# A graph layer with LayerNorm: attributes loaded transposed, running counts on VectorE, mask rows through DRAM, node variances on ScalarE, another order at the start

### What is the reference?

```python
# x [10000, 512], src and dst [5000] (dst sorted), edge_attr_128 [5000, 128], all float32 / int32
def ref(x, edge_rbf, We1, be1, We2, be2, Wn1, bn1, Wn2, bn2, edge_index):
    row, col = (edge_index[0], edge_index[1])          # src, dst
    edge_feature = silu(edge_rbf @ We1 + be1) @ We2 + be2
    msg = edge_feature * x[col]
    agg = segment_sum(msg, row, num_segments=10000)
    return x + (silu(agg @ Wn1 + bn1) @ Wn2 + bn2)
out = layernorm(x + ref(x, edge_attr_128, ...), axis=-1)
```

### What does the change do?

1. The attributes come from the host transposed (128 x 5000, edges in the kernel's tile order), as do `be1` and `bn1`, so `turn_attr` and the bias transposes on TensorE go.
2. The running places of the sort: TensorE now only counts each tile (`counts`), and VectorE adds the running sum (`add_counts`), in place of `places` with its broadcast matmuls and a ScalarE copy.
3. The mask rows are no longer made by TensorE and copied by ScalarE (`mask_of`, `copy_mask`): one transpose, one small store to DRAM, and one broadcast load a block. The transposed messages now rotate through 3 banks instead of 2.
4. In the second half the variances of all four tiles of a block come from ScalarE squares (two tiles before), and `bn_stats` stays for two tiles of the last block.
5. 9 base units lie in the first half and 11 in the second (11 and 9 before), every 3 ticks and every 2.9 ticks (2.5 and 3.5). In the first half a unit's rows lie 4 to a partition.
6. At the start: other DMA order, 12 matmuls without use before the first layer, `edge_hots`, `all_counts` and the sort's slots one to five ticks later; scattering starts 3 ticks later.

```diff
-    EARLY_UNITS = 11
-    LOAD_TICK = [5 + 5 * u // 2 if u < EARLY_UNITS else HALF_TIME + 1 + 7 * (u - EARLY_UNITS) // 2
+    EARLY_UNITS = 9
+    LOAD_TICK = [5 + 3 * u if u < EARLY_UNITS else HALF_TIME + 1 + 29 * (u - EARLY_UNITS) // 10
...
-            return max(0, min(tick, 2 * (tick - 5)))
+            return max(0, min(tick, 2 * (tick - 8)))
...
         def sort_slot(m, j):
-            if (m, j) == (1, 0):
-                return 0
-            n = 2 * m - 1 if j == 1 else 2 * m if j == J - 1 else -1
-            return n if 0 < n <= ROUNDS else None
+            n, rest = divmod(tick_of(m, j) - 6, 2)
+            return n if rest == 0 and 0 <= n <= ROUNDS else None
...
+            def load_mask(m):
+                if m >= 2:
+                    sp.wait_ge(s["scan_done"], C * (m - 1))
+                sp.dma_start(mask[:, m % 2, 0:width(m)],
+                             same_rows[m * M:m * M + width(m)].rearrange("(o h) -> o h", o=1).broadcast_to([P, width(m)])
+                             ).then_inc(mask_in[m % 2], 16)
...
+            sp.wait_ge(s["same_T_ready"], 1)
+            sp.dma_start(same_rows[:].rearrange("(t p) -> t p", p=P), same_T[:, :]).then_inc(s["same_out"], 16)
+            sp.wait_ge(s["same_out"], 16)
+            load_mask(0)
             for b in range(4):
                 sp.wait_ge(msg_out[b], messages_out(b))
             load_msgs(0)
+            load_mask(1)
...
-            def turn_attr(m):
-                pe.wait_ge(attr_in[m % 2], 16 * (m // 2 + 1))
-                need(pe, "h_silu", C * m - 1)
-                for j in range(J):
-                    mm = pe.transpose(y_bank[5 * m % 2][:, RP * j:RP * j + RP], attr[:, m % 2, j, :],
-                                      ident[0:RP, 0:RP])
-                mm.then_inc(s["attr_T_mm"], 1)
...
-            def places(n):
...
-                pe.matmul(bank, ident_r[:, :],
-                          start_of[:, (n - 1) % 3, J - 1, :].unsqueeze(1).broadcast_to([HI, J, P]),
-                          start=True, stop=False)
                 for k in range(J):
-                    mm = pe.matmul(bank[:, k:J, :], is_hi[:, J * n + k, :],
-                                   is_lo[:, J * n + k, :].unsqueeze(1).broadcast_to([RP, J - k, P]),
-                                   start=False, stop=(k == J - 1))
-                mm.then_inc(s["places_mm"], 1)
+                    mm = pe.matmul(bank[:, k, :], is_hi[:, J * n + k, :], is_lo[:, J * n + k, :], start=True, stop=True)
+                mm.then_inc(s["counts_mm"], 1)
...
-            def mask_of(m):
-                need(pe, "mask_copied", m)
-                for j in range(J):
-                    n = edge_rows(m, j)
-                    mm = pe.matmul(s_bank[2][:, P * j:P * j + n],
-                                   same_as_before[:, J * m + j:J * m + j + 1].broadcast_to([P, P]),
-                                   ident_bf[:, 0:n], start=True, stop=True)
-                mm.then_inc(s["mask_mm"], 1)
...
+            def add_counts(n):
...
+                for k in range(J):
+                    before = start_of[:, n % 3, k - 1, :] if k else start_of[:, (n - 1) % 3, J - 1, :]
+                    need(dve, "start_of_ready", J * n + k)
+                    nc.vector.tensor_tensor(start_of[:, n % 3, k, :], bank[:, k, :], before.bitcast(F32), ALU.add
+                                            ).then_inc(s["start_of_ready"], 1)
...
-            def square_out(m):
-                act.wait_ge(s["out_mean"], m + 1)
-                need(act, "out_square", 2 * m)
-                for j in range(2):
+            def square_out(m, half):
+                act.wait_ge(s["out_mean"], 2 * m + half + 1)
+                need(act, "out_square", J * m + 2 * half)
+                for j in range(2 * half, 2 * half + 2):
...
             pe.wait_ge(s["pool_const"], 8)
-            turn_attr(0)
-            pe.wait_ge(s["bias_in"], 32)
-            for n in range(2):
-                pe.transpose(s_bank[0][:, C * n:C * n + C], bias_raw[:, n, :], ident[0:C, 0:C]).then_inc(s["bias_mm"], 1)
-            pe.wait_ge(s["we_lo"], 1)
+            for _ in range(12):
+                pe.matmul(s_bank[0][:, 0:P], ident[:, :], ident[:, :], start=True, stop=True)
+            pe.wait_ge(s["we_hi"], 1)
             for c in range(C):
                 layer1(0, c)
```

More of the change, by code:

```diff
@@ L16, with gnn_kernel @@
 FAR = 16384
-def gnn_kernel(nc, x, src, dst, edge_attr, we1, be1, we2, be2, wn1, bn1, wn2, bn2, out):
+def gnn_kernel(nc, x, src, dst, attr_T, we1, be1, we2, be2, wn1, bn1, wn2, bn2, out):
     N, H = x.shape
-    E, R = edge_attr.shape
+    R, E = attr_T.shape
     assert R == P and H == 4 * P and N < FAR
@@ L158, in gnn_kernel @@
         base_in = [sem(f"base_in{b}") for b in range(RING)]
+        mask_in = [sem(f"mask_in{b}") for b in range(2)]
         first_in = [sem(f"first_in{c}") for c in range(C)]
@@ L277, in base_step @@
                         sp.wait_ge(s["wn2_low"], C)
[L278 to L282, removed]
+                    if u < PLAIN:
+                        sp.dma_start(base[:, u % RING, :, :], x[u * M:u * M + M, :].rearrange("(p k) h -> p k h", k=J)
+                                     ).then_inc(base_in[u % RING], 16)
+                    full = 0 if u < PLAIN else sum(unit_rows(u, k) == P for k in range(J))
+                    if full:
+                        sp.dma_start(base[:, u % RING, 0:full, :],
+                                     x[u * M:u * M + full * P, :].rearrange("(k p) h -> p k h", p=P)
+                                     ).then_inc(base_in[u % RING], 16)
+                    if 0 < full < J:
                         sp.dma_start(base[0:unit_rows(u, full), u % RING, full, :], x[u * M + full * P:N, :]
@@ L356, in _ @@
             gather_dst(0, range(1))
-            for c in range(2, C):
-                pool.wait_ge(we2_in[c], 16)
-                nc.gpsimd.tensor_copy(we2_hi[:, c, :], we2_raw[:, c, :]).then_inc(s["we_hi_pool"], 1)
+            pool.wait_ge(we2_in[2], 16)
+            nc.gpsimd.tensor_copy(we2_hi[:, 2, :], we2_raw[:, 2, :]).then_inc(s["we_hi_pool"], 1)
+            pool.wait_ge(we2_in[3], 16)
+            nc.gpsimd.tensor_copy(we2_hi[:, 3, :], we2_raw[:, 3, :]).then_inc(s["we_hi_pool"], 1)
             gather_dst(0, range(1, J))
@@ L423, in _ @@
                 for j in range(J):
[L424 to L429, removed]
+                    if sort_slot(m, j - 1) is not None and sort_slot(m, j - 1) < ROUNDS:
+                        earlier_only(sort_slot(m, j - 1))
                     tick = tick_of(m, j)
@@ L540, in after_sort_slot, with sorted_at @@
                     copy_hi_T(n + 1)
+            def sorted_at(m, j):
+                if sort_slot(m, j) is not None:
+                    after_sort_slot(sort_slot(m, j))
             def square(t, n, unused, centre, mv):
@@ L600, in _ @@
                     hidden(m + 1, 1)
-                if 0 < m and 2 * m - 1 <= ROUNDS:
-                    after_sort_slot(2 * m - 1)
+                if m == 1:
+                    copy_hi_T(0)
                 base_step(tick_of(m, 1))
@@ L677, in _ @@
                     split_agg(m + 1, 3)
-                if m + 2 < BLOCKS:
-                    copy_mask(m + 2)
-                square_out(m)
+                if m:
+                    norm_out(m - 1, 2)
+                    norm_out(m - 1, 3)
+                if m + 1 < BLOCKS:
+                    square_out(m, 0)
                 base_step(tick_of(m, 3, True))
-            for j in (0, 1, J - 1, 2):
+            norm_out(BLOCKS - 1, J - 1)
+            square_out(BLOCKS - 1, 0)
+            for j in range(J - 1):
                 norm_out(BLOCKS - 1, j)
@@ L697, in layer1 @@
                     pe.wait_ge(s["attr_T_hi_ready"], m + 1)
-                    need(pe, "h_silu", C * m)
-                elif c == 1:
-                    pe.wait_ge(s["attr_T_lo_ready"], m + 1)
-                else:
-                    pe.wait_ge(s["h_silu"], C * m + c - 1)
-                w, bank = slice(P * c, P * c + P), y_bank[(5 * m + 1 + c) % 2][:, 0:EW]
-                pe.matmul(bank, we1_lo[:, w], attr_T_hi[:, :], start=True, stop=False)
-                pe.matmul(bank, we1_hi[:, w], attr_T_hi[:, :], start=False, stop=False)
+                need(pe, "h_silu", C * m + c - 1)
+                w, bank = slice(P * c, P * c + P), y_bank[c % 2][:, 0:EW]
+                pe.matmul(bank, we1_hi[:, w], attr_T_hi[:, :], start=True, stop=False)
+                if m == 0 and c == 0:
+                    pe.wait_ge(s["we_lo"], 1)
+                pe.matmul(bank, we1_lo[:, w], attr_T_hi[:, :], start=False, stop=False)
                 if c == 0:
@@ L780, in sort_step @@
                 if n < ROUNDS:
-                    places(n)
+                    counts(n)
                     pairs(n)
@@ L842, in _ @@
                                      ).then_inc(s["total_T_mm"], 1)
-                    if j == 1 and more:
```

(69 more changed lines are left out.)

262 lines of the change are left out of this document (105 added, 157 removed).

### What did one profiled run look like?

How to read it: one execution, slowest core, us unless ns; L and a number is a source line. 1 busy time by engine, 2 the same in 40 slices (tenths; PEclk the granted TensorE clock), 3 DMA queues, 4 the chain that set the end, 5 groups by cost and what they waited for, 6 DMA issues and landing times.

```text
span 483.8 us, 6603 instructions
## 1 busy us (share of the span) xinstructions
PE 432.9 (89%) x2155; PEld 347.5 (72%) x2155; DVE 360.4 (75%) x846; ACT 283.2 (59%) x505; POOL 279.8 (58%) x265
## 2 busy tenths in 40 slices
PE   3898999999999988908999899899999998999950
PEld 2586888888887766606888688688888887888830
DVE  2985468788999984326688969797999896978440
ACT  4343536678766765704356575676858677684630
POOL 4834586758865687417224255836677748726361
PEclk9998999999999999967999999999999999999985
DMA  5475578579978899979673334663549443302120
GB/s 178 136 202 155 158 198 251 167 235 306 285 238 301 268 288 358 303 202 374 256 269 112 123 124 165 222 238 108 186 166 327 165 158 123 124 33 101 43 89 22
DMA packets 53594, 93.81 MB, mean 194 GB/s; under 512 B 16184, under 2 KB 18240, under 8 KB 53560
## 3 DMA queue, kind: packets, MB, share of 16 engines
q1 hardware_dynamic: 26116, 48.25, 30.0%
q0 software_dynamic: 27024, 44.60, 29.0%
q10 hardware_dynamic: 420, 0.54, 0.4%
HBM read 57.98 MB, written 40.96 MB: 205 GB/s over the span
## 4 chain that ended last, share of the span: by engine, by line
PE 41%; DVE 5%; ACT 3%; issue 2%; DMA 2%; POOL 1%; POOLq 0%; DVEq 0%; ACTq 0%; SPq 0%
PE y_bank L893 6%; PE y_bank L898 6%; PE y_bank L894 6%; PE z_bank L909 4%; PE z_bank L914 4%; PE z_bank L910 4%; PE s_bank L882 3%; PE s_bank L909 2%; PE s_bank L914 2%; PE s_bank L910 2%; DMA msg_rows<-rows,pos_int 1%; DVE act_lo L939 1%; DVE agg_T L1216 1%; ACT squares L543 1%; ACT base L563 1%
## 5 line engine op out<-in xcount | busy, mean ns | idle before, releaser
L939 DVE TENSOR_TENSOR act_lo<-silu,act_hi 128x500 fp32r<-128x500 f32 (+2 forms) x80 | 52.7, 673 | 36.2 <-ACT silu L639 31.7
L720 PE MATMUL z_bank<-we_lo,act_hi 128*125 128x512 f32 x160 | 66.1, 413 | 3.9 <-DVE rows L965 2.0
L350 POOL DMA_INDIRECT rows<-in_x,dst_int x40 | 54.2, 1355 | 26.2 <-issue 10.7
L893 PE MATMUL y_bank<-act_hi,wn_lo 128*128 128x512 f32 (+1 forms) x160 | 63.0, 394 | 5.6 <-ACT silu L639 4.7
L389 POOL DMA_INDIRECT msg_rows<-rows,pos_int x40 | 53.7, 1344 | 18.5 <-DVE rows L965 8.3
L458 POOL DMA_INDIRECT out_rows<-rows,store_index x40 | 42.9, 1073 | 35.9 <-ACT rows L646 26.7
L721 PE MATMUL z_bank<-we_hi,act_hi 128*125 128x512 f32 x160 | 63.4, 396 | 0.0
L894 PE MATMUL y_bank<-act_hi,wn_hi 128*128 128x512 f32 (+1 forms) x160 | 62.2, 389 | 0.0
L563 ACT ACTIVATE base<-base,base_shift,base_rstd 128x512 f32<-128x512 f32 (+1 forms) x79 | 59.4, 810 | 4.6 <-DVE base_shift L1038 4.6
L627 ACT ACTIVATE act_hi<-agg_T 128x512 fp32r<-128x512 f32 (+1 forms) x40 | 24.9, 622 | 53.2 <-DVE agg_T L1216 53.0
L400 POOL DMA_INDIRECT rows<-in_x,own_index x40 | 41.3, 1032 | 21.6 <-issue 21.3
(11 more groups left out here) (183 smaller groups left out, 1058.6 us busy)
## 6 DMA issues: line engine op xcount, KB each, us to landing
base<-in_x SPq DMA_DIRECT2D x19, 1024.0 KB, 7.7
out_rows<-base SPq DMA_DIRECT2D x11, 1024.0 KB, 11.9
msgs<-msg_rows SPq DMA_DIRECT2D x8, 1024.0 KB, 9.5
attr<-in_edge_attr SPq DMA_DIRECT2D x9, 250.0 KB
base<-in_L_gnn_We SPq DMA_DIRECT2D x4, 256.0 KB, 7.3
base<-in_L_gnn_Wn SPq DMA_DIRECT2D x1, 1024.0 KB, 5.3
msgs<-in_L_gnn_Wn SPq DMA_DIRECT2D x1, 1024.0 KB, 7.9
msgs<-msg_rows SPq DMA_DIRECT2D x4, 256.0 KB, 3.6
```

Of the source, the lines that this page charges most:

```text
L350: pool.indirect_dma_start(out=rows[0:RP, xd_slot(m), j, :], out_offset=None, in_=x, in_offset=bass.IndirectOffsetOnAxis(ap=dst_int[:, J * ...
L720: pe.matmul(bank, hi[:, k, :], we2_lo[:, k, :], start=(k == 0), stop=False)
L893: pe.matmul(bank, wn1_lo[:, k, w], act_hi[:, 0, k, e], start=(k == 0), stop=False)
L939: nc.vector.tensor_tensor(target, whole, high.bitcast(F32), ALU.subtract).then_inc(s[name], 1)
```

### How fast was the old version?

| | before |
|---|---|
| median of 3 runs | 491.08 us (486.26 to 491.76) |
| the profiled execution | 485.52 us, span 483.8 us |
| TensorE (PE) busy | 432.9 us, 89% |
| VectorE (DVE) busy | 360.4 us, 75% |
| ScalarE (ACT) busy | 283.2 us, 59% |
| GpSimd (POOL) busy | 279.8 us, 58% |
| moved by DMA | 93.81 MB, mean 194 GB/s |

### What did the forecast say?

The prediction took TensorE to bound both halves where they run steadily. Matmuls removed, 12.7 us, plus 3 us at the start, some 16 us, came off a time between 486 and 491: 473 us, range 463 to 486.

### What happened to the run time?

Slower: a run takes 4.6% more time than it did.

| | before | after |
|---|---|---|
| median, runs on one chip | 489.94 us (486.26 to 491.76) | 510.31 us (507.8 to 510.86) |
| ratio | 1 | 1.046, 95% interval 1.0411 to 1.0508 |
| the profiled execution | 485.52 us, span 483.8 | 510.86 us, span 509.1 |
| PE / DVE / ACT / POOL busy, us | 432.9 / 360.4 / 283.2 / 279.8 | 436.4 / 357.3 / 283.3 / 290.3 |

A forecast was written before the change was run, and what follows sets the result against it.

The forecast's parts named there:

- loses eighteen statistics of 0.7 us and gains the two units. Both about cancel: Second half, VectorE: eighteen statistics of 0.7 us leave, two base units of about 5 us each arrive; load about unchanged.
- where it has room: Second half, ScalarE: gains some 20 us of work, which it was said to have room for.
- Matmuls taken out of it should come off the end: Both halves, TensorE: removed matmuls shorten the kernel, as long as VectorE keeps up; 12.7 us together.
- 12.7 us: TensorE work saved: transposes 4.7, identity matmuls about 2.3, mask matmuls about 2.2, count matmuls 3.5 us; some 11 in first half.
- 5 us to spare: Steady windows of both halves: VectorE was said to have 5 us of slack in 50.
- about 10 had been said: First half, VectorE: forty small adds for the running places, about 10 us, to cancel against two base units moved out.
- 3.5 + 2.3 us: Sort slots, TensorE: count matmuls cut from 1280 to 512 columns save 3.5 us; ten identity matmuls removed save about 2.3.
- About 3 us: Start of the kernel: the new order should give back about 3 us of TensorE's waiting.
- The wait of 2.1 us: TensorE's wait for the first places, 2.1 us, counted among the waits at the start.
- should stay as it is: Join of the two halves: no change expected.
- The move of the units: Two base units of about 5 us each, first to second half: cancels on VectorE, takes DMA out of the first half.
- The other side that was named: Second half: nearly full VectorE and ScalarE make TensorE wait two to three us in ten blocks; 497 us; slower given 0.06.

### Why was the prediction wrong?

The prediction was 473 us, faster; measured were 510.3, slower. The main cause of the measured outcome is the moved block statistics of the second half, which the prediction had called neutral: with the old statistics and the old order of variance, power, shift and norm put back, and all else changed, the kernel took 486.0 us, 24.3 us less.

1. **The step that failed: VectorE "loses eighteen statistics of 0.7 us and gains the two units. Both about cancel", and ScalarE gains some 20 us "where it has room".** It added up busy time of in-order engines and did not follow the chain of one block. The statistics that left VectorE became squares on ScalarE, the last of them after the first activation of the next block, and the block's variance moved behind the first two `update_low` steps of the next block on VectorE. So the variance came 6.1 to 10.9 us after the start of the block's last sum, against 1.7 to 1.8 before, and the shift 8.3 to 19.4 us after it, against 4.0 to 8.7. The shift stands in VectorE's queue ahead of the next block's scans. Between variance and shift lies the power -0.5 on GpSimd, in one queue with gathers and scatters of 1.3 us each. VectorE's waits for GpSimd's powers in the second half grew from 4.6 to 24.4 us, and were 3.4 with this part undone. With the blocks' power left out and a small VectorE multiply in its place, the changed kernel took 490.7 us, 19.6 less, with all squares still on ScalarE and the variance as late as in the changed kernel. Both powers replaced in this way in the kernel before moved it only from 488.9 to 485.4. So most of the loss passes through that round trip.

2. **It is not the power's place alone.** Putting the block's power first in GpSimd's queue left the time at 510.4 us: in the second half VectorE still waited 24.3 us for powers, less for the blocks' and more for the base units'. Putting the norms back to their old places on ScalarE as well gave 509.3. What remains within the part is the late variance. The squares on ScalarE ended 4.1 to 5.6 us after the last sum began, and the later place on VectorE adds the rest; what each costs was not run apart.

3. **"Matmuls taken out of it should come off the end", 12.7 us, some 11 of it in the first half.** The matmuls did go, but the first half did not shorten by them: with the gain at the start it ended 2.9 us ahead. A TensorE busy 50 us of 50 was read as a TensorE whose work sets the time, and VectorE, from a mean over 50 us, as having 5 us to spare; but from 125 to 150 us it had been busy 24.21 of 25, and 23.88 of the next 25. It got 11.4 us of adds in this half (about 10 had been said). From 80 to 200 us TensorE of the changed kernel stood 6.6 us for a small select of the sort on GpSimd and 5.4 us for a table that VectorE makes, neither of which it did before, and its mean clock fell from 1.00 to 0.94. With the running places put back on TensorE, 5.8 us of matmuls more by the prediction's own prices, the kernel got 4.7 us faster (481.3 against 486.0, block statistics as before), and these stops shrank from 12.2 to 5.6 us. So taking the running places off TensorE, priced at a gain of 3.5 + 2.3 us, was a loss of 4.7. The path from the adds to the stops is not shown. VectorE's waits for the base units' powers in the first half, 11.0 us against 0.6, lie in the same stretch.

4. **"About 3 us" at the start was mis-sized.** The first message came 3.5 us earlier, as said, but message 14 came 14.4 us earlier. Part of that lead is work put off, as the sort and the scatters start later: with the block statistics and the running places as before, the lead at message 14 is 13.5 us and at the last message 10.3. The wait of 2.1 us counted to the start lay at 41 us, in the sort.

5. **The join "should stay as it is".** From the last message to the first transposes it took 13.6 us instead of 11.1.

6. **The move of the units** was priced at nothing for VectorE and named as relief for the DMA. It gained 6.2 us (492.2 with the old table, 486.0 with the new, block statistics as before): 6.9 us less in the first half, 3.8 more in the second.

7. **The other side that was named** had the right place, waits of two to three us in each of ten blocks, and gave 497 us. It blamed fullness and the added units. The second half took 30.1 us more over ten blocks, 3 us a block, of which the units are under 4 in all; what made the waits was the round trip over GpSimd, and of the gain of 16 us that they were set against, nearly nothing came.

With both harmful parts out, the kernel took 481.3 us against 489.9 before on the same chip, a ratio of 0.986 (0.980 to 0.992). That is what the rest of the change is worth.

### What carries over to other kernels?

Before moving an operation to an engine "with room", follow the chain that it feeds: count from the last input to the first in-order engine that stands still for the result, and look at what is queued ahead at every hop. A tiny operation on an engine that also issues indirect DMAs costs its place in that queue, not its length: here 7.3 us of waiting for a power of 1.04 us, and 11.8 us for a select of 0.64 us. Moving it forward helps only if its input is ready then. A busy TensorE is not proof that fewer matmuls pay, least of all when the replacement goes to an engine that is nearly full itself; look at windows of 25 us and not only at 50. And before acting on the releaser that a profile names, look up in the program what the instruction waits for: here two candidates ended 0.01 us apart, and the one named was not waited for at all.

### What did the runs show of the hardware that was not expected?

A stop of TensorE of 3.36 us was followed by 4 us at a granted clock of 0.50, in which a 512-column matmul started every 0.43 us instead of 0.23. That is some 2 us of work lost on top of the stop, which the waits do not list.

Moving the powers off GpSimd changed the kernel before by only 3.5 us, where almost nothing waited for them, although most of them held that engine for 1.0 to 1.5 us each.
